# Scores of the first layer in 64x64 tiles, q spread by VectorE, and two elementwise steps on GpSimd

## What was changed

`scores0` takes two heads at a time: 64 partitions of keys against q of the same 64 partitions, `Qbd` with two column sets instead of four. VectorE writes both sets itself, each with a factor per partition (`of_head`, 1 for the channels of one head of the pair and 0 for those of the other), and the DMAs `spread_first` and `spread_q`, the clearing, and their semaphores go. A bank of `pA` now has the scores of one head pair of both halves, so `mask_scores` waits for both halves' scores, `attend0` for both masks, and the next group's first scores for both masks. The cap of the exponential of r (`cap_exp_r`) and the cast to `gate_hi` (`split_gate_hi`, all halves but 0 and 16) move from VectorE to GpSimd. `KX` takes the place of `Qbd[0]` as room for keys of the second layer. The call lists of ScalarE, VectorE and TensorE are put in another order throughout, and all 25 `keep_clock` calls are gone. The multiplications of the head weights come after the first projections of z and q.

```diff
+    out.append(s[:, :2] // DH % 2 == t[:, :2])
...
-        Qbd = ring("Qbd", 2, [P, H, S])
+        Qbd = ring("Qbd", 2, [P, 2, S])
+        KX = sb("KX", [P, 4 * S])
...
-            def spread_q(g):
-                m = g % 2
-                sp.wait_ge(qi_ready, 2 * g + 2)
-                if g > 1:
-                    sp.wait_ge(a_done, 2 * g - 2)
-                for h in range(H):
-                    r = slice(DH * h, DH * h + DH)
-                    sp.dma_start(Qbd[m][r, h, :], QI[m][r, :]).then_inc(q_spread[m], DMA)
...
+            def split_gate_hi(kh):
+                pool.wait_ge(gate_ready, kh + 1)
+                if kh > 1:
+                    pool.wait_ge(c_done, kh - 1)
+                nc.gpsimd.tensor_scalar(gate_hi[kh % 2][:], gate[kh % 2][:], 1.0, 1.0, ALU.mult, ALU.mult).then_inc(gate_hi_ready, 1)
...
+            def cap_exp_r(g):
+                pool.wait_ge(er_ready, g + 1)
+                if g > 0:
+                    pool.wait_ge(rln_ready, g)
+                nc.gpsimd.tensor_scalar(ecap[:], er[:], EXP_CAP, 0.0, ALU.min, ALU.max).then_inc(ecap_ready, 1)
...
                 if kh < KH0:
...
-                    to, n = QI[g % 2][:, kh % 2 * (S // 2):(kh % 2 + 1) * (S // 2)], S // 2
+                    if g > 1:
+                        dve.wait_ge(a_done, 2 * g - 2)
+                    own = slice(kh % 2 * (S // 2), (kh % 2 + 1) * (S // 2))
+                    for i in range(2):
+                        last = nc.vector.scalar_tensor_tensor(Qbd[g % 2][:, i, own], pQ[:, 0:S // 2], of_head[:, i:i + 1],
+                                                              eq[kh % 2][:, 0:S // 2], ALU.mult, ALU.mult)
+                    last.then_inc(qi_ready, 1)
...
             def mask_scores(g, x):
...
-                dve.wait_ge(a_done, i + 1)
+                dve.wait_ge(a_done, 2 * g + 2 if g < G0 else i + 1)
...
-            for m in range(2):
-                nc.vector.memset(Qbd[m][:], 0.0).then_inc(q_zeroed, 1)
...
             def scores0(g, x):
...
-                if g > 0:
-                    pe.wait_ge(at_ready, 2 * g + x - 1)
-                for j in range(TILES):
-                    for w in range(2):
-                        line = 2 * j + w
-                        a = nc.tensor.matmul(pA[w * WIN:(w + 1) * WIN, x, j * H * OWN:(j + 1) * H * OWN],
-                                             ki[kh % NK][:, line * WIN:(line + 1) * WIN],
-                                             Qbd[g % 2][:, :, x * (S // 2) + line * OWN:x * (S // 2) + (line + 1) * OWN],
+                if g > 0 and x == 0:
+                    pe.wait_ge(at_ready, 2 * g)
+                for line in range(2 * TILES):
+                    for pair in range(2):
+                        r = slice(2 * DH * pair, 2 * DH * (pair + 1))
+                        at, q = x * (S // 2) + line // 2 * 2 * OWN, x * (S // 2) + line * OWN
+                        a = nc.tensor.matmul(pA[line % 2 * WIN:(line % 2 + 1) * WIN, pair, at:at + 2 * OWN],
+                                             ki[kh % NK][r, line * WIN:(line + 1) * WIN], Qbd[g % 2][r, :, q:q + OWN],
                                              start=True, stop=True)
...
             def attend0(g, x):
                 kh = 2 * g + x
-                pe.wait_ge(at_ready, 2 * g + x + 1)
+                pe.wait_ge(at_ready, 2 * g + 2)
...
-            mean_x(1); var_x(0); multiply_gate(0, pC); var_x(1); multiply_head(0, pHead[0]); multiply_head(1, pHead[1])
-            pe.wait_ge(wraw_ready[0], 1)
-            keep_clock(2, pC); multiply_gate(1, pO); keep_clock(2, pC)
...
+            mean_x(1); var_x(0); multiply_gate(0, pC); var_x(1)
+            pe.wait_ge(xln_ready, 1)
             pe.wait_ge(x_in[2], DMA)
+            mean_x(2); project_z(0); var_x(2); project_q(0); multiply_head(0, pHead[0]); multiply_head(1, pHead[1])
+            project_z(1); project_k(0); multiply_gate(1, pO); project_v(0); sum_gate(0, 0); project_z(2); mean_x(3)
```

More of the change, by code:

```diff
@@ L114, in masks_before, with masks_read @@
     return 2 * g + x if g < G0 else KH0 + g - G0 if g < G0 + NA else last_scores(KH0 + g - G0) - 2 + x
+def masks_read(g):
+    if g < G0 + NA:
+        return KH0 - 2 if g < G0 + 2 else KH0
+    return KH0 + 2 * (g - G0 - NA) + 2 if g < G0 + NA + 2 else KH0 + g - G0 - 1
 def piece_of(g):
@@ L173, in build @@
         QI = ring("QI", 2, [P, S])
-        Qbd = ring("Qbd", 2, [P, H, S])
-        KI1 = [t[:, b * 2 * S:(b + 1) * 2 * S] for t in (X[:].rearrange("p c w -> p (c w)"), Qbd[0][:].rearrange("p h s -> p (h s)"))
-               for b in range(2)]
+        Qbd = ring("Qbd", 2, [P, 2, S])
+        KX = sb("KX", [P, 4 * S])
+        KI1 = [t[:, b * 2 * S:(b + 1) * 2 * S] for t in (X[:].rearrange("p c w -> p (c w)"), KX[:]) for b in range(2)]
         AT = [ring(f"AT{m}", 2, [P, 2 * S]) for m in range(2)]
@@ L212, in build @@
         qi_ready, ki_ready = sem("qi_ready"), sem("ki_ready")
-        q_spread = [sem(f"q_spread{m}") for m in range(2)]
-        first_spread = [sem(f"first_spread{x}") for x in range(2)]
         a_done, at_ready, att_done = sem("a_done"), sem("at_ready"), sem("att_done")
@@ L391, in gated_out @@
                 nc.gpsimd.tensor_tensor(og[:, g % PG, :], o_r[g % 2][:], fac[:], ALU.mult).then_inc(og_ready, 1)
[L393 to L398, removed]
+            split_gate_hi(1); split_gate_lo(1); split_gate_hi(2); split_gate_lo(2); split_gate_hi(3); split_gate_lo(3)
+            cap_exp_r(0); split_gate_hi(4); split_gate_lo(4); split_gate_hi(5); split_gate_lo(5); cap_exp_r(1)
+            split_gate_hi(6); split_gate_lo(6); split_gate_hi(7); split_gate_lo(7); split_gate_hi(8); split_gate_lo(8)
+            cap_exp_r(2); split_gate_hi(9); split_gate_lo(9); gated_out(0); cap_exp_r(3); split_gate_hi(10)
+            split_gate_lo(10); gated_out(1); split_gate_hi(11); split_gate_hi(12); split_gate_lo(11); split_gate_lo(12)
+            gated_out(2); split_gate_hi(13); cap_exp_r(4); split_gate_lo(13); gated_out(3); split_gate_hi(14)
+            cap_exp_r(5); split_gate_lo(14); split_gate_hi(15); gated_out(4); cap_exp_r(6); split_gate_lo(15)
+            cap_exp_r(7); gated_out(5); gated_out(6); split_gate_hi(17); split_gate_lo(17); cap_exp_r(8)
+            split_gate_hi(18); split_gate_lo(18); split_gate_hi(19); cap_exp_r(9); split_gate_lo(19); gated_out(8)
+            split_gate_hi(20); split_gate_lo(20); cap_exp_r(10); split_gate_hi(21); split_gate_lo(21); cap_exp_r(11)
+            gated_out(9); gated_out(10); split_gate_hi(22); split_gate_lo(22); cap_exp_r(12); split_gate_hi(23)
+            gated_out(11); split_gate_lo(23); cap_exp_r(13); cap_exp_r(14); gated_out(12); gated_out(13); cap_exp_r(15)
+            gated_out(14)
         @block.scalar
@@ L544, in _ @@
[L544 to L548, removed]
@@ new lines, in _ @@
+            gate_log(0); copy_hi(1); log_x(2); gate_exp(1); exp_x(2); gate_log(1); copy_v(0); decay_exp_q(0)
+            decay_exp_k(0); gate_exp(2); split_hi(2); gate_log(2); square_x(3); decay_exp_q(1); copy_v(1); gate_exp(3)
+            decay_exp_k(1); gate_log(3); log_x(3); decay_exp_q(2); exp_x(3); gate_exp(4); decay_exp_k(2); gate_log(4)
+            copy_v(2); exp_r(0); copy_r(0); copy_v(3); gate_exp(5); decay_exp_q(3); decay_exp_k(3); gate_log(5)
+            copy_v(4); square_o(0); decay_exp_q(4); sigmoid_log(0); gate_exp(6); decay_exp_k(4); split_hi(3)
@@ new lines, in _ @@
+            gate_log(6); exp_r(1); copy_r(1); log_ms(0); copy_v(5); decay_exp_q(5); gate_exp(7); copy_v(6)
+            decay_exp_k(5); gate_log(7); decay_exp_q(6); decay_exp_k(6); square_o(1); gate_exp(8); exp_r(2); gate_log(8)
+            copy_r(2); sigmoid_log(1); copy_v(7); decay_exp_q(7); gate_exp(9); decay_exp_k(7); copy_v(8); gate_log(9)
+            decay_exp_q(8); decay_exp_k(8); log_ms(1); factor(0); gate_exp(10); sigmoid_log(2); gate_log(10); exp_r(3)
+            copy_r(3); copy_v(9); square_o(2); gate_exp(11); factor(1); gate_log(11); decay_exp_q(9); decay_exp_k(9)
@@ new lines, in _ @@
+            copy_v(10); log_ms(2); gate_exp(12); decay_exp_q(10); gate_log(12); decay_exp_k(10); square_o(3); copy_v(11)
+            sigmoid_log(3); exp_r(4); copy_r(4); gate_exp(13); log_ms(3); factor(2); decay_exp_q(11); decay_exp_k(11)
+            gate_log(13); square_o(4); decay_exp_q(12); copy_v(12); decay_exp_k(12); gate_exp(14); factor(3)
+            gate_log(14); exp_r(5); copy_v(13); copy_r(5); log_ms(4); gate_exp(15); sigmoid_log(4); decay_exp_q(13)
+            gate_log(15); sigmoid_log(5); decay_exp_k(13); factor(4); decay_exp_q(14); decay_exp_k(14); exp_r(6)
@@ new lines, in _ @@
+            square_o(5); copy_r(6); sigmoid_log(6); square_x(4); decay_exp_q(15); decay_exp_k(15); log_ms(5); copy_v(14)
+            exp_r(7); copy_r(7); log_x(4); factor(5); square_o(6); exp_x(4); copy_v(15); log_ms(6); split_hi(4)
+            factor(6); square_x(5); sigmoid_log(7); last_sigmoid(7); log_x(5); square_x(6); copy_shared(); exp_x(5)
```

(86 more changed lines are left out.)

190 lines of the change are left out of this document (27 added, 163 removed).

## The program it belongs to

```python
def _gla(x, Wq, Wk, Wv, Wg1, Wg2, Wr, gn, Wo):    # H = 4 heads of 32, chunks CS = 32
    q = x @ Wq * Dk ** (-0.5); k = x @ Wk; v = x @ Wv
    gk = jax.nn.log_sigmoid(x @ Wg1 @ Wg2) / 32.0
    gc = jnp.cumsum(gk, axis=2)
    q_i = q * jnp.exp(gc); k_i = k * jnp.exp(-gc)
    A = jnp.where(mask, jnp.einsum('ncthd,ncshd->nchts', q_i, k_i), 0.0)
    o_intra = jnp.einsum('nchts,ncshd->ncthd', A, v)
    ...
    o = o / jnp.sqrt(jnp.mean(o * o, -1, keepdims=True) + EPS) * gn.reshape(H, Dv)
    return (o.reshape(N, L, H * Dv) * (r * jax.nn.sigmoid(r))) @ Wo
```

## Where the time went without the edit

| | before |
|---|---|
| time, median | 179.78 us |
| span of the profiled core | 180.0 us (the cores: 175.2 to 180.0) |
| TensorE busy | 164.6 us (91%), 3178 instructions |
| VectorE busy | 147.9 us (82%), 259 instructions |
| ScalarE busy | 139.1 us (77%), 267 instructions |
| GpSimd busy | 46.7 us (26%), 46 instructions |
| TensorE, `keep_clock` (L840) | 9.9 us, 25 matmuls (50 records) |
| TensorE, first scores (L940) | 16.2 us, 128 matmuls (256 records), 6.5% of the chain of waits |
| VectorE, clearing `Qbd` (L788) | 3.5 us, 2 instructions |
| mean granted TensorE clock of core 1 | 0.972 |

### Profiler output for the unedited kernel

How to read it: one execution, slowest core, us unless ns; L and a number is a source line. 1 busy time by engine, 2 the same in 40 slices (tenths; PEclk the granted TensorE clock), 3 DMA queues, 4 the chain that set the end, 5 groups by cost and what they waited for, 6 DMA issues and landing times.

```text
span 180.0 us, 7667 instructions; the slowest of 8 cores (175.2 to 180.0 us)
## 1 busy us (share of the span) xinstructions
PE 164.6 (91%) x3178; PEld 118.7 (66%) x3178; DVE 147.9 (82%) x259; ACT 139.1 (77%) x267; POOL 46.7 (26%) x46
## 2 busy tenths in 40 slices
PE   2979978999989999999999999999899989999992
PEld 1548766878767677787465778755656676765661
DVE  5662698999999998999898849978989787757962
ACT  2274599998987978896796768998898995867580
POOL 6000004050524542225522200221152053122230
PEclk9995899999999999999999999999999996999999
DMA  6833253103341424210202022101110200000101
GB/s 133 215 125 113 37 96 69 39 13 67 50 91 27 88 46 83 52 36 4 60 0 62 7 47 51 20 7 26 29 31 5 33 4 4 4 7 4 61 22 44
DMA packets 27427, 8.60 MB, mean 48 GB/s; under 512 B 24512, under 2 KB 25504, under 8 KB 27392
## 3 DMA queue, kind: packets, MB, share of 16 engines
q1 hardware_dynamic: 26800, 7.41, 20.0%
q10 hardware_dynamic: 416, 0.35, 0.9%
q0 software_dynamic: 176, 0.35, 0.8%
HBM read 2.63 MB, written 0.52 MB: 18 GB/s over the span
## 4 chain that ended last, share of the span: by engine, by line
PE 56%; ACT 16%; issue 9%; DMA 7%; DVE 7%; POOL 1%; SPq 1%; DVEq 0%; ACTq 0%; POOLq 0%
PE pAO L940 7%; DMA Whead<-in_head 5%; PE pAO L1044 4%; PE pAO L997 4%; PE pQK L892 4%; PE pAO L959 3%; PE pQK L893 3%; PE pC L923 3%; ACT v L449 2%; PE pC L840 2%; PE pGV L876 2%; PE pAO L1017 2%; PE pC L924 2%; DMA Qbd<-QI 2%; PE pGV L877 2%
## 5 line engine op out<-in xcount | busy, mean ns | idle before, releaser
L381 POOL TENSOR_TENSOR gate_lo<-gate,gate_hi 128x512 f16<-128x512 f32 x22 | 26.3, 1194 | 92.9 <-DVE gate_hi L664 92.9
L391 POOL TENSOR_TENSOR og<-o_r,fac 128x512 f32<-128x512 f32 x14 | 17.9, 1276 | 34.0 <-ACT fac L526 18.6
L439 ACT ACTIVATE gexp<-pGV 128x512 f32<-128x512 f32 x24 | 14.4, 598 | 6.6 <-PE pGV L877 6.3
L714 DVE TENSOR_TENSOR AT<-pAO,CONST 128x1024 f32<-128x1024 f32 x16 | 19.3, 1215 | 0.0
L657 DVE SCALAR_TENSOR_TENSOR gate<-pGV,gln 128x512 f32<-128x512 f32 x24 | 16.5, 687 | 2.5 <-ACT gln L459 1.9
L721 DVE TENSOR_TENSOR AT<-pAO,CONST 128x1024 f32<-128x1024 f32 x12 | 14.7, 1221 | 3.8 <-PE pAO L997 3.7
L459 ACT ACTIVATE gln<-gcap 128x512 f32<-128x512 f32 x24 | 15.2, 635 | 2.3 <-DVE gcap L650 2.1
L940 PE MATMUL pAO<-Qbd,ki 128*64 128x128 f32 x256 | 16.2, 276 | 0.6 <-DMA Qbd<-QI 0.6
L892 PE MATMUL pQK<-F,Whi 128*128 128x512 f16 (+1 forms) x48 | 16.5, 346 | 0.2
L893 PE MATMUL pQK<-F,Wlo 128*128 128x512 f16 (+1 forms) x48 | 16.4, 343 | 0.0
L940 PEld LDWEIGHTS pAO<-Qbd,ki 128*64 128x64 f32 x256 | 13.8, 137 | 2.2 <-DMA Qbd<-QI 0.8
(11 more groups left out here) (161 smaller groups left out, 423.9 us busy)
## 6 DMA issues: line engine op xcount, KB each, us to landing
Qbd<-QI SPq DMA_DIRECT2D x28, 64.0 KB, 2.0
X<-in_x SPq DMA_DIRECT2D x4, 260.0 KB, 6.7
F<-U0hi SPq DMA_DIRECT2D x14, 64.0 KB, 2.5
F<-U0lo SPq DMA_DIRECT2D x14, 64.0 KB, 2.6
XRES<-in_xres SPq DMA_DIRECT2D x1, 512.0 KB, 3.4
F<-U SPq DMA_DIRECT2D x16, 32.0 KB, 2.1
F<-UL SPq DMA_DIRECT2D x12, 32.0 KB, 2.1
CONST<-in_const SPq DMA_DIRECT2D x1, 336.0 KB, 8.6
```

What stands on the lines that cost most here:

```text
L381: nc.gpsimd.tensor_tensor(gate_lo[kh % 2][:], gate[kh % 2][:], gate_hi[kh % 2][:], ALU.subtract).then_inc(gate_lo_ready, 1)
L391: nc.gpsimd.tensor_tensor(og[:, g % PG, :], o_r[g % 2][:], fac[:], ALU.mult).then_inc(og_ready, 1)
L714: nc.vector.tensor_tensor(to[:].rearrange("p (a w q) -> p a w q", w=2, q=OWN), pA[:, x, :].rearrange("p (a q) -> p a q", q=OWN).unsqueeze( ...
```

## On the chip

The edit cost 5.7% of the run time.

The changed kernel takes 188.95 us in the median of 4 runs (187.60 to 189.33), the kernel before, on the same chip, 179.45 (178.29 to 181.68): the ratio is 1.057, 95% interval 1.047 to 1.067, so it is slower by 9.5 us. Some executions of any kernel here run slower, with the cores of one die at a lower clock; ratios, and the times of the two kernels in which they shift the median (the casts and caps moved alone, and all three causes at once), leave them out.

The account below looks back on a forecast made before the run. TensorE was taken to set the first layer's pace, busy 72.08 of 75 us. Terms 4.5 + 1 + 1 - 1.5 + 1 = 6 us, less 0.8 for other engines, gave 174.6 us, range 170.0 to 179.5.

Parts of the forecast that it names:

- A scores pass gets 0.3 us shorter, 4 to 5 us in all, nearly all on the path.: First layer: scores on 64x64 tiles save about 0.3 us per pass, 4 to 5 us over 16 passes.
- VectorE: 7 us more, 16.6 and a clearing less, about 10 less, worth 1 us.: VectorE writes q twice but loses casts, caps and a clearing; TensorE mostly hides the waits, so 1 us gained.
- Both masks must be done before the next scores; 1.5 us, as TensorE has other work for that time.: First layer: next scores and attention wait for both masks, taking 1.5 us off the gain.
- Multiplying the head weight later and fewer fillers give 1 us.: At the start: the later head weight multiplication and fewer filler matmuls gain 1 us.
- way to the other side: 15 to 40 us: without fillers TensorE idles, its clock falls, 6 us lost beyond the coupling: 184 us; chance of slower 0.08.
- The way from gate to its low half grows, and 45 us more fit on GpSimd.: GpSimd: 38 more operations, 45 us on top of 46.7, fit; gate to low half grows from 1.6 to 2.4 us.
- The spread by DMA, 1 us.: Dropping the DMA spread of q, once 3.62 us on the chain and partly hidden in later passes, gains 1 us.

Follow-up runs that it names:

- all three causes at once: Changed kernel with the thin second multiplication of q, 38 thin GpSimd operations and 11 fillers at the start: mean 183.0 us, against 180.42 for the kernel before.

## Review

### Why the prediction was wrong

Forecast was 174.6 us; measured were 188.95, against 179.45 before. The direction was wrong, and the main cause is the part that was to bring the gain: **the new scores, with q written twice by VectorE and both masks tied to both halves' scores, cost more in waits than they save in matmuls. Put alone into the kernel before, with its orders, they made it 14.7 us slower (194.03 us, ratio 1.082, interval 1.072 to 1.092).**

The runs make a path from one kernel to the other. The new scores alone: 194.03 us. With the new call orders, and without the fillers (the matmuls whose product nobody reads), 196.28: 2 us more. With the casts and caps on GpSimd as well, the changed kernel, 188.95: 7 us less. So what takes back 7 of the 17 us is the move to GpSimd, although the same move made in the kernel before cost 1.5% (181.59 us). VectorE was busy for 157.8 us without the move there, and for 147.9 in the kernel before, which may be why. The new orders, with the fillers gone, win time in the first layer, where the third piece of `Y` (the residual's output, written near the layer's end) begins at 107.5 us instead of 112.2, and lose more in the second, 76.3 us instead of 70.0 from there to the last product with r.

Step by step:

- *"A scores pass gets 0.3 us shorter, 4 to 5 us in all, nearly all on the path."* The price was right and even low: two passes took 1.09 us instead of 1.90, and TensorE was busy 10.0 us with them instead of 16.2. **That it lies on the path is the step that failed.** TensorE was 72 of 75 us busy in the first layer, but VectorE was 67 on the core that was read, and up to 71 on the others. Two engines were within a few per cent of being the bound, and the change eased one and loaded the other. With the scores alone TensorE waited 16.6 us for VectorE, where it had waited 1.9.
- *"VectorE: 7 us more, 16.6 and a clearing less, about 10 less, worth 1 us."* Its busy time went from 147.9 to 145.9 us, and in the same 75 us of the first layer from 66.8 to 70.9 us before to 68.4 to 70.9 after, over the cores. The doubled multiplications cost 7 as said (13.9 us in 32 instructions of 474 ns, for 6.7). What was missing is that an instruction of VectorE that reads two SBUF tensors, or works from SBUF to SBUF with a scalar, can be held up while GpSimd works: the gate's cap went from 470 to 635 ns in the mean (up to 1.50 us), `fac_ln` from 691 to 773. With the casts and caps moved alone these two groups gave back 5.4 of the 16.6 us, and the kernel got slower. The kernel's gain of 7 us from the move, with the new scores in, was not foreseen either.
- *"Both masks must be done before the next scores; 1.5 us, as TensorE has other work for that time."* This tie was mis-sized most. With the scores alone VectorE idled 4.7 us in front of masks whose other half was not computed, and TensorE 7.0 us in front of projections of q; where the trace was followed, the multiplication that empties their bank stood behind such a mask in VectorE's list. Thinning the second multiplication gave back 5 us of the 14.7; about 9 stayed, with the ties, the old orders and the other part of the doubled work in them. The step forgot that TensorE's list is in order: it stops at the first call that is not ready.
- *"Multiplying the head weight later and fewer fillers give 1 us."* The fillers' sign was wrong. Without them TensorE idled around 11 to 15 us and its clock was 0.78 and 0.79 from 10 to 20 and 20 to 30 us, in the mean of the cores; with 11 matmuls put back into that gap it was 1.00 and 0.98, and the kernel 2.9 us faster (186.04 us). The prediction's way to the other side had named this, at 6 us. The clock at the start was worth less: 1.2 us of lead at 40 us, of which 0.6 was left near the first layer's end; the rest of the 2.9 us came in the second layer, and its cause is open.
- *"The way from gate to its low half grows, and 45 us more fit on GpSimd."* They fit, since TensorE waited only 1.4 us for GpSimd, and the 38 operations took 26.2 us, 0.69 each. Making them 32 times narrower gave back 2.5 us (186.41 us), port, way and all.
- *The spread by DMA, 1 us.* It went, and with it its 3.62 us on the chain; no run isolates its worth.

The sum had no term for the second layer, whose scores did not change, though its orders did and its fillers went. There the changed kernel took some 4 us more than before (74.0 against 69.8 us from the third piece of `Y` to the last product with r, medians of the cores in one profiled execution), and TensorE's gaps without any visible wait were 3.9 us instead of 0.8.

What stays open: with the fillers in, GpSimd's operations narrow, and the second multiplication narrow, the changed kernel still takes some 183 us against 180.4, from two times. No run separates in that rest the ties of the masks, the new orders, and the longer issue gaps of TensorE. Putting the second layer's calls back into the order of before changed nothing for the better (190.17 us), but its gaps grew to 5.8 us, so the order of that layer is not cleared by it. That the scores with their tie and doubled write are the cause is shown in the orders of before; how much of the tie is left in the new ones is not.

### What to carry to other kernels

When the first engine is busy 96% of a stage and the second 90% or more, work taken from the first is worth nothing if it comes back on the second: read all cores, and price the stage by the second engine after the change. A layout that makes one consumer wait for two producers ties two in-order lists together; its price is not the operation's length but everything that stands behind it in both lists, and it is worth trying alone before the rest is fitted around it. Work moved from VectorE to GpSimd comes back in part as blocked time of VectorE's SBUF-only instructions, so count those that can meet it; the same move cost 1.5% where VectorE was busy for 147.9 us and won 7 us where it was busy for 157.8. Matmuls that nobody reads are no waste in TensorE's gaps at the start, where 11 of them were worth 2.9 us, if not all by the clock there.

### What the hardware showed that was not expected

TensorE has gaps in the middle of a run of equal small matmuls, where no semaphore stands. In the changed kernel's second layer, cores 0, 3 and 6 (and 1, 2 and 4) stop at the same two places of their instruction list, 24 and 14 records before the end of a group:

```profile
146.46 0.92 PE L988 MATMUL pAO<-QI,X 32*64 32x64 f32 x24 [1.58 <-issue]
163.34 0.45 PE L988 MATMUL pAO<-QI,KX 32*64 32x64 f32 x14 [1.40 <-issue]
```
```profile
144.91 0.92 PE L988 MATMUL pAO<-QI,X 32*64 32x64 f32 x24 [0.61 <-issue]
161.79 0.45 PE L988 MATMUL pAO<-QI,KX 32*64 32x64 f32 x14 [1.16 <-issue]
```
```profile
145.19 0.58 PE L988 MATMUL pAO<-QI,X 32*64 32x64 f32 x24 [0.76 <-issue]
...
161.58 0.45 PE L988 MATMUL pAO<-QI,KX 32*64 32x64 f32 x14 [1.44 <-issue]
```

With 11 fillers more ahead of them (22 records, core 4) the gap is in another place of the group:

```profile
145.10 1.55 PE L988 MATMUL pAO<-QI,X 32*64 32x64 f32 x46 [0.72 <-issue]
```

24 and 22 make 46: this first stop moved with the count of instructions from the start of the program, not with the work. The second has no counterpart there 22 records earlier, so that a count decides all stops is not shown. That it is the supply of instructions is argued and not shown either: a group's 64 records take 1.09 us in the kernel before too, where such gaps were 0.8 us in all on the profiled core. Nor do the new 64x64 scores bring them by themselves: put alone into the kernel before they make, with its fillers, 3434 matmul records against 3384 in the changed kernel, and the gaps are 1.1 us in the median of the cores. In the six kernels with the new orders they are 2.7 to 4.5 us, and 5.8 where only the second layer has the old order.
